# Linear attention tiles: the divisor's three VectorE steps each go one product later, and TensorE turns y after both state halves

### Which function is being tuned?

```python
def _L1_attn_ref(x, w_attn, w_proj):      # x: (B=16, T=256, C=128), H=16 heads of D=8
    def _linear_attention(q, k, v):
        def step(carry, qkv_t):
            S, z = carry
            qt, kt, vt = qkv_t
            S = S + kt[..., :, None] * vt[..., None, :]
            z = z + kt
            num = jnp.einsum('bhi,bhij->bhj', qt, S)
            den = jnp.sum(qt * z, axis=-1, keepdims=True)
            return ((S, z), num / (den + EPS))      # EPS = 1e-06
        ...
    q, k, v = jnp.split(x @ w_attn, 3, axis=-1)
    q = jax.nn.elu(to_tbhd(q)) + 1.0
    k = jax.nn.elu(to_tbhd(k)) + 1.0
    y = _linear_attention(q, k, v)
    return y.transpose(1, 0, 2, 3).reshape(B, T, C) @ w_proj

x = x + _L1_attn_ref(_layernorm(x, axis=-1), L1_attn_w_attn, L1_attn_w_proj)
```

### Which lines change?

On VectorE the addition of the constant leaves the end of iteration i and goes into iteration i + 1, between the next tile's two products with the state halves; the reciprocal goes from there to behind the second product, and the division to behind the product with k. On TensorE the turn of y goes from ahead of the second state half to behind it. The operations and their operands stay the same.

```diff
--- before.py
+++ after.py
@@ -730,10 +730,10 @@
                     l_cumulate(i - 3, 1 - u, (k4 - 3) % 4, 0)
                 if u == 0 and within(i, 4, NT + 4):
                     l_turn_q(i - 3, (k4 - 3) % 4, pairs - 2)
+                if within(i, 3, NT + 3):
+                    l_cumulate(i - 3, 1 - u, (k4 - 3) % 4, 1)
                 if within(i, 5, NT + 5):
                     l_turn_y(i - 5, 1 - u)
-                if within(i, 3, NT + 3):
-                    l_cumulate(i - 3, 1 - u, (k4 - 3) % 4, 1)
                 if u == 1 and within(i, 4, NT + 4):
                     l_before(i - 4, pairs - 2)
                 if within(i, 0, NT):
@@ -1271,13 +1271,15 @@
                 if within(i, 4, NT + 4):
                     l_query(i - 4, u, k4, 0)
                 if within(i, 5, NT + 5):
-                    l_reciprocal(i - 5)
+                    l_eps_added(i - 5, 1 - u, pairs - 3 + u)
                 if within(i, 4, NT + 4):
                     l_query(i - 4, u, k4, 1)
                 if within(i, 5, NT + 5):
-                    l_divide(i - 5, 1 - u)
+                    l_reciprocal(i - 5)
                 if within(i, 4, NT + 4):
                     l_query_k(i - 4, u, k4, pairs - 2)
+                if within(i, 5, NT + 5):
+                    l_divide(i - 5, 1 - u)
                 if u == 1 and within(i, 6, NT + 6):
                     l_residual(i - 6, u)
                 if within(i, 2, NT + 2):
@@ -1288,8 +1290,6 @@
                     l_join(i - 4, pairs - 2)
                 if u == 0 and within(i, 6, NT + 6):
                     l_residual(i - 6, u)
-                if within(i, 4, NT + 4):
-                    l_eps_added(i - 4, u, pairs - 2)
                 if isinstance(i, int) and 1 <= i < NCH:
                     stats_chunk(NCH + i, reloaded)
             steady(dve, 12, 6, NT + 6, linear_attention, 4)
```

### What did one profiled run look like?

How to read it: one execution, slowest core, us unless ns; L and a number is a source line. 1 busy time by engine, 2 the same in 40 slices (tenths; PEclk the granted TensorE clock), 3 DMA queues, 4 the chain that set the end, 5 groups by cost and what they waited for, 6 DMA issues and landing times.

```text
span 797.8 us, 15931 instructions
## 1 busy us (share of the span) xinstructions
PE 580.9 (73%) x3745; PEld 429.4 (54%) x3747; DVE 503.5 (63%) x1815; ACT 402.9 (51%) x1476; POOL 383.8 (48%) x556
## 2 busy tenths in 40 slices
PE   4999999999999997021999749999997301033992
PEld 2677777777777765010999714455554200013872
DVE  3675566666666654501788549999999477402871
ACT  1677777667777774100676525677775300001550
POOL 1463444433443444275355446777776100474774
PEclk9999999999999999555999959999999555555996
DMA  9823100000000000012122140000000000011330
GB/s 330 295 83 85 33 2 0 0 0 0 0 0 0 0 2 1 14 54 61 52 68 67 36 105 0 2 2 0 0 0 0 0 0 1 24 54 54 100 100 17
DMA packets 37102, 32.79 MB, mean 41 GB/s; under 512 B 5784, under 2 KB 34203, under 8 KB 36800
## 3 DMA queue, kind: packets, MB, share of 16 engines
q1 hardware_dynamic: 32512, 23.73, 10.0%
q0 software_dynamic: 4544, 8.54, 3.2%
HBM read 18.45 MB, written 14.71 MB: 42 GB/s over the span
## 4 chain that ended last, share of the span: by engine, by line
DVE 21%; PE 15%; issue 10%; POOL 8%; DMA 2%; DVEq 1%; ACT 1%; POOLq 0%; SPq 0%; ACTq 0%
POOL sorted L400 7%; PE bank L623 6%; PE bank L631 5%; DVE num L1238 5%; DVE geT L1320 2%; DVE arena L1225 2%; DVE yl L1259 1%; PE bank L616 1%; DVE ph L1212 1%; DVE lden L1250 1%; DVE rdn L1254 1%; DVE fn L973 1%; DVEq L1188 1%; DVE arena L1232 1%; DVE xt L1266 1%
## 5 line engine op out<-in xcount | busy, mean ns | idle before, releaser
L378 POOL TENSOR_TENSOR pr<-pr,rden 128x256 f32<-128x256 f32 x64 | 39.4, 616 | 161.8 <-DVE rden L1023 160.8
L400 POOL DMA_INDIRECT sorted<-xt,slots x64 | 61.7, 965 | 97.4 <-DVE slots L1153 78.5
L866 ACT ACTIVATE fnT<-bank 128x128 f32<-128x128 f32 x78 | 22.2, 284 | 170.7 <-PE bank L616 170.4
L1014 DVE CUSTOM_DVE_ANT_0 sneg<-bank,cf 128x128 f32<-128x128 f32 (+1 forms) x256 | 76.2, 354 | 45.8 <-PE bank L496 45.6
L973 DVE TENSOR_SCALAR fn<-xr 128x128 f32<-128x128 f32 x78 | 28.3, 363 | 86.1 <-DMA xr<-sorted 85.6
L791 ACT ACTIVATE pr<-sneg,mneg 128x128 f32<-128x128 f32 x128 | 50.4, 394 | 60.0 <-DVE mneg L1014 60.0
L422 POOL TENSOR_TENSOR arena<-ph,lv 128x1024 f32<-128x1024 f32 x32 | 62.4, 1950 | 28.6 <-DVE ph L1212 28.6
L473 PE MATMUL bank<-nT,wqkv_sb 128*128 128x256 f32 x256 | 71.9, 405 | 0.8 <-ACT nT L826 0.8
L623 PE MATMUL bank<-fnT,arena 128*128 128x128 f32 x468 | 69.4, 287 | 0.0
L687 PE MATMUL bank<-arena,cf 128*128 128x512 f32 x128 | 68.0, 615 | 1.7 <-POOL arena L422 1.6
L631 PE MATMUL bank<-arena,hT 128*128 128x128 f32 x468 | 67.3, 281 | 0.4 <-ACT hT L874 0.3
(11 more groups left out here) (190 smaller groups left out, 1400.8 us busy)
## 6 DMA issues: line engine op xcount, KB each, us to landing
sorted<-pad SPq DMA_DIRECT2D x78, 66.0 KB, 1.7
xr<-sorted SPq DMA_DIRECT2D x78, 66.0 KB, 1.8
w_sb<-in_w SPq DMA_DIRECT2D x1, 4624.0 KB, 14.3
xt<-in_x SPq DMA_DIRECT2D x4, 512.0 KB, 8.9
w_sb<-in_w SPq DMA_DIRECT2D x1, 2048.0 KB, 17.9
xt<-x_mid SPq DMA_DIRECT2D x4, 512.0 KB, 6.0
sorted<-xt,slots POOLq DMA_INDIRECT x64, 2.3
wqkv_sb<-in_wqkv SPq DMA_DIRECT2D x1, 768.0 KB, 6.6
```

What stands on the lines that cost most here:

```text
L400: pool.indirect_dma_start(dst, bass.IndirectOffsetOnAxis(ap=slots[:, t:t + 1].bitcast(u32), axis=0), xt[:, t, :], None).then_inc(rs("scatt ...
L1014: ins = dve.tensor_tensor_reduce(sneg[:, h % 4, tb:2 * tb + 1, :].rearrange("p n s -> p (n s)"), Sb[h % 2][:, tb * P:(2 * tb + 1) * P], ma ...
```

### How fast was the old version?

| | |
|---|---|
| median of 3 runs | 800.59 us (800.33 to 801.11) |
| the profiled execution's own time | 799.59 us |
| its span | 797.8 us |
| busy in the span | PE 580.9 us (73%), DVE 503.5 (63%), ACT 402.9 (51%), POOL 383.8 (48%) |
| linear attention, steady stretch | about 485 to 605 us of the span |
| in 540 to 560 us (20.00 us) | PE 19.08 us, DVE 19.62, ACT 14.82, POOL 14.59, granted clock 1.00 |

### What was predicted before the run?

VectorE sets the pace before, but the late turn of y lengthens a TensorE-ScalarE loop: some 0.35 us lost per sequence, 5.6 us over 16, less a little in the pipeline's ends, giving 805.5 us, range 799 to 809.5.

### Did it help?

New time over old: 1.0062, so slower.

The changed kernel takes 805.58 us (median of 4 runs, 804.20 to 806.68); the kernel before takes 800.46 us beside it (800.00 to 801.11). The ratio is 1.0062, with a 95% interval of 1.0045 to 1.0080, so the change costs about 5.1 us. The profiled execution took 804.20 us, with a span of 802.4 us.

The account below looks back on a forecast made before the run.

Parts of the forecast that it names:

- What sets the pace before: In the stage where the change acts, VectorE sets the pace, TensorE just behind: 19.62 and 19.08 us busy in 20.00.
- The addition of the constant: On VectorE, 0.68 us after the reduction, at most 0.24 between two products; could save some 0.5 us per sequence.
- The first tile of a sequence (u = 0): Loop from turn of y to qkv: next qkv at about 544.15 instead of 543.74, about 0.4 us more.
- The second tile (u = 1): Iterations with u = 1: no loss, since TensorE stops waiting for y.
- How many sequences: Whole kernel: some 0.35 us lost in each of 16 sequences, 5.6 us, less a little in the pipeline's ends.
- The other side: Rival: ScalarE loop has slack, VectorE stays the bound, 0.5 us times 16 saved, about 793 us; chance of faster 0.22.

### Why the time was right, and which of its steps were not

The main cause: moving the turn of y behind the second state half lengthens a ring between TensorE and ScalarE that one tile hands to the next, and the ring, not VectorE, then sets the pace. The ring is: TensorE turns y, ScalarE copies it out, TensorE turns the next rows and does the router's products, ScalarE copies the turned rows (lnT), and TensorE's next qkv product reads them. That part of the change alone, with VectorE untouched, takes 805.59 us, where the full change takes 805.58 and the kernel before 800.46. With both limbs of the ring shortened (TensorE turns the next rows and does the router's products ahead of y, ScalarE copies lnT right behind y) the kernel is back at 800.99 us with VectorE's part and the late turn of y still in it.

- **What sets the pace before.** The prediction said VectorE, with TensorE just behind (19.62 and 19.08 us busy in 20.00). The traces fit that: in the loop of the kernel before VectorE waits only once in four tiles, for 0.16 to 0.17 us. Once VectorE's part of the change alone is made, it waits 0.38 to 0.62 us for TensorE ahead of each tile's first product, and the time stays at 800.52 us.
- **The addition of the constant.** The prediction laid its 0.68 us to its place right after the reduction, and expected no more than the reciprocal's 0.24 us between two products. It fell to 0.17, but the reason given was not the right one. In the kernel before, 30 of the 32 additions have GpSimd's outer product of k and v under way, and each ends 0.02 to 0.04 us behind it; the last two, in the same place behind the reduction but with none under way, take 0.17 us. And with VectorE's part of the change alone, the one addition that stands between two products and still meets an outer product takes 0.51 us.
- **The first tile of a sequence (u = 0).** The prediction followed the chain turn of y, copy of y, squares and router's rows, lnT, qkv, and got 0.4 us more. From qkv to qkv the trace has 4.78 us instead of 4.22, 0.56 more. The step that it left out is TensorE's own order: TensorE waits for the copy of y before it turns the next rows (0.46 us idle), the router's products come behind that, and lnT waits another 0.22 us for them. The step is real: with only ScalarE's order changed, so that lnT comes right behind y, the kernel takes 809.91 us, and nothing is given back.
- **The second tile (u = 1).** The prediction saw no loss, since TensorE stops waiting for y. That wait, up to 0.20 us, is gone, but one of 0.21 us for the copy of y stands in its place. In most turns of the loop one of the two such iterations takes 4.48 us instead of 4.33, and the other 4.38 us in both kernels; the two with u = 0 take 4.79 instead of 4.22 and 4.99 instead of 4.52. Over the loop four tiles take 18.64 us instead of 17.44, so a sequence loses 0.60 us, and not 0.35.
- **How many sequences.** 16 times 0.35 us gave 5.6 us, "less a little in the pipeline's ends" 4.9 us over the kernel before, and the measured loss is 5.1. That the two lie so close is in part luck, as two wrong terms met: the loss per sequence was too small, and the count too large. VectorE's reductions, one for each tile, show where it falls: from the first to the ninth they take 34.06 us instead of 34.74, so the change gains there, and with TensorE's part alone they take 34.68 us, so that part costs nothing there. The loss comes in the loop's five turns, ten sequences, 1.20 us in each turn, 6.0 us. In the code the router's rows and products, which lie in the ring, begin only with the tenth and eleventh iterations; that this is why the first tiles are free was not tried.
- **The other side.** If VectorE stayed the bound, the prediction had 793 us. No run came near it. VectorE's part alone gives 800.52 us, and the whole change with the ring shortened on both sides gives 800.99: TensorE takes VectorE's place at once. With both limbs shortened four tiles take 17.46 us against 17.44 before, and TensorE's waits in them come to 0.81 us for the copy of y, ahead of y's projection, and 0.35 us for ScalarE's copy of v. The first of these the kernel before does not have, so the late turn of y may hide VectorE's saving there too; no run took it away. What VectorE saves shows only in the first tiles, 1.48 us up to the ninth reduction when it is made alone.

What also stays open is what VectorE's part is worth once both limbs are shortened: 0.65 us between two runs whose intervals overlap.

### What carries over to other kernels?

When an instruction moves back on one engine, follow what its result releases on the next engine, and there everything that stands behind the release in that engine's own order, until the chain comes back to the first engine: if the way round is longer than the period, it is the new period. Here four tiles went from 17.44 to 18.64 us. Follow every way round, also the one in which the first engine waits for the same result itself, since shortening only one of two gave nothing here (809.91 us and 806.85 us against 805.58) and both together gave the loss back (800.99, before 800.11 beside it). And count the rounds in which the ring is closed, as the first iterations of a software pipeline lack some of its work.

### What did the runs show of the hardware?

The addition of the constant, 16 elements wide, takes 0.17 us or up to 0.96 us in the same place of the kernel before. Its timeline beside GpSimd's outer product (L422):

```profile
604.40 0.69 DVE L1250 TENSOR_SCALAR lden<-num 128x16 f32<-128x16 f32 x1
...
608.95 0.43 DVE L1250 TENSOR_SCALAR lden<-num 128x16 f32<-128x16 f32 x1
...
612.79 0.17 DVE L1250 TENSOR_SCALAR lden<-num 128x16 f32<-128x16 f32 x1
```

```profile
603.10 1.95 POOL L422 TENSOR_TENSOR arena<-ph,lv 128x1024 f32<-128x1024 f32 x1 [0.67 <-DVE ph L1212]
...
607.39 1.95 POOL L422 TENSOR_TENSOR arena<-ph,lv 128x1024 f32<-128x1024 f32 x1 [0.66 <-DVE ph L1212]
...
611.11 0.19 POOL L428 TENSOR_SCALAR lve<-lsq 128x1 f32<-128x1 f32 x1
```

The outer product ends at 605.05 and at 609.34, and the addition at 605.09 and 609.38, 0.04 us behind it both times; the third, with no outer product under way, takes 0.17 us. The reduction in front, 1.34 us, takes as long beside the outer product as without it (1.35 us at 611.32). Of the 32 additions of this kernel, 28 more have an outer product under way, and each ends 0.02 or 0.03 us behind it; the last one has none and takes 0.17 us. The addition behaves as if it had to wait for GpSimd. Its place on VectorE is not what counts. In the kernel with VectorE's part of the change alone, one addition stands between two products and still meets an outer product, which ends at 488.84; it takes 0.51 us and ends at 488.87:

```profile
488.36 0.51 DVE L1250 TENSOR_SCALAR lden<-num 128x16 f32<-128x16 f32 x1
```

```profile
486.88 1.96 POOL L422 TENSOR_TENSOR arena<-ph,lv 128x1024 f32<-128x1024 f32 x1
```

The Trainium skill, GPSIMD Engine Reference, Specifications, says that GpSimd's SBUF interfaces are shared with VectorE, with contention for VectorE instructions in a 2-port mode or with two SBUF inputs. This trace agrees in so far as the addition, with one SBUF input and its output in SBUF, is held to the end of the outer product; that it runs in such a mode no run here shows, and GpSimd's work was not varied. In the loop of the changed kernel the addition comes when the outer product is over and takes 0.17 us (at 541.44 and 546.09), so for that instruction its new place is the better one.

TensorE's wait for the copy of y before it turns the next rows guards one PSUM bank (`bank[7]` in the code), which holds both. The Trainium skill, PSUM — Partial Sum Buffer, Terms, says that a TensorE write and a ScalarE read of the same bank and quadrant at once are a collision. No run here shows one, since no run took that order away without another in its place: where the next rows went ahead of y, they waited for the copies of the iteration before.
